# A two-layer compressed interaction network on 8 cores: ACT issues the half-swaps of chunks 0 to 2 on its own DMA queue, and chunks 1 and 2 get layer 2's factor from two Relus

## The chip, the cores and the metric

The kernel runs on one Trainium2 chip, on 8 of its cores. Each core takes 128 of the 1024 batch rows and no data passes between cores. The metric is device time in microseconds of the slowest core, so what counts is the core that ends last.

Engine names: PE is TensorE, DVE is VectorE, ACT is ScalarE, POOL is GpSimd, SP is SyncE, which computes nothing and only issues DMAs. Each engine runs its own instructions strictly in order and waits on semaphores.

## The reference

`x` has shape (1024, 32 fields, 64 dims). Each layer multiplies every hidden row with every field, and a 1x1 convolution sums the products:

```
z = einsum('bhd,bfd->bhfd', hidden, x)         # hidden = x in layer 1
y = relu(w @ z + b)                            # 128 output rows
layer 1: hidden, direct = y[:, :64], y[:, 64:] # hidden feeds layer 2
layer 2: direct = y
output  = concat(direct of both layers).sum(over the 64 dims)
```

All in float32.

## The kernel before

**Tiling.** A core's 128 batch rows x 64 dims are 8192 columns, cut in 16 chunks of 512. Layer 1 of a chunk takes 4 tiles of 128 product rows (the symmetric pairs are folded, the squares come as one more small matmul), layer 2 takes 16. Work goes in steps of two tiles: 2 steps for layer 1, 8 for layer 2. A step is one DVE multiply of a factor in PSUM (`row_ps` in layer 1, `hidden_ps` for the first four steps of layer 2, `swapped_ps` for the last four) with two tiles of rotated fields (`x_rot`), and matmuls of the product `z`.

**Kinds.** A step of kind N feeds `z` to PE as float32. In kinds P and V, ACT rounds `z` to `zh` (line 519), POOL (kind P) or DVE (kind V) subtracts to get `zl` (line 302), and PE takes three products, `zh,wh`, `zh,wl` (line 459) and later `zl,wh` (line 470). `z`, `zh` and `zl` are rings of 6 slots.

**Rounds.** Round r is 10 steps, at 0 to 9: the two layer-1 steps of chunk r+1, then the eight layer-2 steps of chunk r. Every engine walks the same list, and tables say after which step of a round a side job runs. On ACT: `copy_swapped` at 3, `copy_row` of chunk r+2 at 4, `relu_hidden` of chunk r+1 at 5, `relu_direct` at 7, `copy_hidden` at 8 (each behind that step's rounding). The only table entries for the order are constants written by hand.

**Layer 2's factor.** A chunk's 64 hidden rows must stand twice over 128 partitions, in `hidden_ps` and, with the quarters swapped, in `swapped_ps`. Chunk 0 gets `hidden_ps` by two Relus straight from the sums (line 535). From chunk 1 on, one Relu writes `hidden[0:64]` in SBUF (line 541), SP copies it to rows 64 to 127 by DMA (line 353), and `copy_hidden` brings all to PSUM (line 548). For every chunk SP then issues three more DMAs, the swap (lines 354 to 356), and ACT copies the result to `swapped_ps` (line 568).

**SP's order.** All DMAs stand on SP's one queue. In a round: the swap at 5; `move_squares` and `load_ahead` at 6, which holds `sq_parts` (after POOL's `sq_low`, line 671), the next `x_row` and four `x_rot` loads of 512 KB.

Of the kernel before, what the change touches and what calls it, by code (L numbers as in the profile page):

```python
# [27 lines left out]
P = 128  # L28
QUAD = 32
# [4 lines left out]
HID = SIZE // 2  # L34
C = 512
NCHUNK = CORE_BATCH * DIM // C
# [30 lines left out]
JOINED = "0100010000"  # L67

COPY_HIDDEN_AT = 8
MOVE_SQUARES_AT, COPY_SWAPPED_AT, RELU_HIDDEN_AT, RELU_DIRECT_AT, COPY_ROW_AT = 6, 3, 5, 7, 4  # L70

SQUARE_GROUP_AT = (7, 3)
# [101 lines left out]
def build(nc, x_rots, x_rows, x_own, x_first, w_first, w2, out_direct, out_top):  # L174
    with ExitStack() as ctx:
# [99 lines left out]

        def hiddens(chunk):

            return chunk + 2

        def group_chunks(g):  # L280

# [13 lines left out]
        def subtract(eng, step):  # L295

            eng.wait_ge(s_high, count(step.n + 1, SPLIT))

            if step.n >= RING:
                wait(eng, s_mmlow, count(step.n - RING + 1, SPLIT))  # L300
            from_z = z_ps[:, :] if step.kind == DVE else z[:, slot(step), :]
            eng.tensor_tensor(zl[:, slot(step), :], from_z, zh[:, slot(step), :].bitcast(F32),  # L302
                              ALU.subtract).then_inc(s_low[step.kind], 1)

        def sums_of_first(chunk):

# [4 lines left out]
        @block.sync  # L311
        def _(sp):
            def load_row(chunk):
                row = x_rows[bass.ds(chunk * P, P), :] if chunk else x_first[:, C:2 * C]
                sp.dma_start(x_row[:, chunk % XBUF, :], row).then_inc(s_row[chunk % XBUF], 16)

            def load_w1(i):
                at = slice(W1_AT[i], FIRST_W if i else W1_AT[1])
                sp.dma_start(raw_w1[:, at], w_first[:, at]).then_inc(s_w1[i], 16)

            def load_rot(chunk, g):
                to = x_rot[:, chunk % XBUF, g * PAIR:(g + 1) * PAIR, :].rearrange("p t c -> p (t c)")
                sp.dma_start(to, x_rots[bass.ds((chunk * GROUPS + g) * P, P), :]).then_inc(s_rot[chunk % XBUF][g], 16)

            def load_x_sq(g):

                wait(sp, s_sq_high, 2 * g)
                chunks = group_chunks(g)
                sp.dma_start(x_sq[0:len(chunks) * QUAD, :],
                             x_own[bass.ds(chunks[0] * QUAD, len(chunks) * QUAD), :])\  # L330
                  .then_inc(s_x_sq, 16)

            def move_squares(chunk):
                g, q = divmod(chunk - SQ_ALONE, SQ_GROUP)
                buf, rows = chunk % SQ_BUF, slice(q * QUAD, (q + 1) * QUAD)

                sp.wait_ge(s_sq_low, g + 1)
                sp.wait_ge(s_sqmm, chunk - SQ_BUF + 1)
                for quadrant, part in enumerate((sq_low, sq_high, sq_high)):
                    sp.dma_start(sq_parts[quadrant * QUAD:(quadrant + 1) * QUAD, buf, :].bitcast(F32),  # L340
                                 part[rows, g % SQ_BUF, :].bitcast(F32)).then_inc(s_sq_parts[buf], 16)

            def load_w2(i):
                at = slice(i * QUARTER, (i + 1) * QUARTER)
                sp.dma_start(raw_w2[:, at, :], w2[:, at, :]).then_inc(s_w2[i], 16)

            def swap(chunk):

                sp.wait_ge(s_hidden, chunk + 1)
                wait(sp, s_swapped_ps, chunk)  # L350
                if chunk:
                    wait(sp, s_hidden_ps, hiddens(chunk - 1))
                    sp.dma_start(hidden[HID:P, :], hidden[0:HID, :]).then_inc(s_doubled, 16)
                sp.dma_start(swapped[0:QUAD, :], hidden[QUAD:HID, :]).then_inc(s_swapped, 16)
                sp.dma_start(swapped[QUAD:QUAD + HID, :], hidden[0:HID, :]).then_inc(s_swapped, 16)
                sp.dma_start(swapped[QUAD + HID:P, :], hidden[0:QUAD, :]).then_inc(s_swapped, 16)


            def load_ahead(r):

                if r + 3 < NCHUNK:
                    sp.wait_ge(s_row_ps, r + 1)
                    if r < SQ_ALONE:
                        sp.wait_ge(s_sq, 2 * (r + 1))
                    load_row(r + 3)
                    for s in STEPS:
                        if (s.layer, s.chunk) == (2, r) and s.k in (HIDDEN_HALF, HIDDEN_HALF + 1):
                            sp.wait_ge(s_prod, s.n + 1)
                            load_rot(r + 3, s.group())
                for s in STEPS:  # L370
                    if (s.layer, s.chunk) == (2, r - 1) and s.k >= HIDDEN_HALF + 2:
                        sp.wait_ge(s_prod, s.n + 1)
                        load_rot(r + 2, s.group())
                if r == 0:
                    for g in range(2, GROUPS):
                        load_rot(2, g)

            sp.dma_start(x_base[:, :], x_first[:, 0:C]).then_inc(s_base, 16)
            load_row(0)
            load_w1(0)  # L380
            load_w1(1)
            load_row(1)
            load_rot(1, 0)
            load_rot(1, 1)
            load_w2(0)
            load_w2(1)
            load_w2(2)
            load_row(2)
            load_w2(3)
            load_x_sq(0)  # L390
            swap(0)
            for g in range(2):
                load_rot(2, g)
            for g in range(2, GROUPS):
                load_rot(1, g)
            for step in STEPS:
                if step.at == RELU_HIDDEN_AT and 0 <= step.round < NCHUNK - 1:
                    swap(step.round + 1)
                if step.at == MOVE_SQUARES_AT and 0 <= step.round < NCHUNK - 2:
                    move_squares(step.round + 2)  # L400
                    for g in range(1, GROUPS_SQ):
                        if step.round == squares_round(g) - 2:
                            load_x_sq(g)
                    load_ahead(step.round)


            sp.wait_ge(s_sum_direct, NCHUNK)
            sp.dma_start(out_direct, sum_direct[:, :]).then_inc(s_out, 16)
            sp.wait_ge(s_sum_top, CORE_BATCH)
            sp.dma_start(out_top, sum_top[:, :]).then_inc(s_out, 16)  # L410
            sp.wait_ge(s_out, 32)

        @block.tensor
        def _(pe):
# [3 lines left out]
            def high_part(step):  # L418
                y = sums_of(step)
                if step.first() and (step.layer, step.chunk) == (2, 1):  # L420

                    pe.wait_ge(s_hidden, 2)
                    pe.wait_ge(s_direct, 4)
                if step.first() and step.layer == 1 and step.chunk > 1:

                    pe.wait_ge(s_hidden_ps, hiddens(0))
                    pe.wait_ge(s_hidden, step.chunk)
                    pe.wait_ge(s_direct, 2 * step.chunk)
                if step.first() and step.layer == 2 and step.chunk >= Y2BUF:
# [78 lines left out]
        def _(act):  # L508
# [19 lines left out]
            def relu_hidden(chunk):  # L528
                y = sums_of_first(chunk)
                summed(1, chunk)  # L530

                if not chunk:
                    act.wait_ge(s_w1[1], 16)
                    for half in range(2):
                        act.activation(hidden_ps[half * HID:(half + 1) * HID, :], y[0:HID, :],  # L535
                                       ACT.Relu, bias=bias_of(1, slice(0, HID))).then_inc(s_hidden_ps, 1)

                wait(act, s_swapped, 48 * chunk)
                wait(act, s_doubled, 16 * (chunk - 1))
                wait(act, s_hidden_ps, hiddens(chunk - 1) if chunk else 0)  # L540
                act.activation(hidden[0:HID, :], y[0:HID, :], ACT.Relu, bias=bias_of(1, slice(0, HID)))\  # L541
                   .then_inc(s_hidden, 1)

            def copy_hidden(chunk):

                act.wait_ge(s_doubled, 16 * chunk)
                act.wait_ge(s_prod, hidden_half_done(chunk - 1))
                act.activation(hidden_ps[:, :], hidden[:, :], ACT.Copy).then_inc(s_hidden_ps, 1)  # L548

# [79 lines left out]
            copy_row(1)  # L629
            square_alone(1)  # L630
            relu_hidden(0)
            round_w2(0)
            relu_direct(0)
            for step in STEPS[T1 // PAIR:]:
# [10 lines left out]
                    copy_row(step.round + 2)  # L645
                if step.at == RELU_HIDDEN_AT and step.round < NCHUNK - 1:
                    relu_hidden(step.round + 1)
                if step.at == RELU_DIRECT_AT and step.round < NCHUNK - 1:
                    relu_direct(step.round + 1)
                if step.at == COPY_HIDDEN_AT and step.round < NCHUNK - 1:  # L650
                    copy_hidden(step.round + 1)
                for g in range(GROUPS_SQ):
                    if step.at == SQUARE_GROUP_AT[g > 0] and step.round == squares_round(g):
# [209 lines left out]
```

## Time and profile before

| | |
|---|---|
| median of 3 runs | 259.18 us (258.32 to 260.44) |
| the profiled execution | 258.69 us |
| its span (first to last instruction, slowest core) | 256.9 us |
| spans of the 8 cores | 252.3 to 256.9 us |
| busy on the slowest core | PE 96%, DVE 91%, POOL 88%, ACT 85% of the span |
| chain that ended last | PE 85%, DMA 5%, POOL 3%, ACT 3%, issue 3% |

A span of a core is from its first to its last instruction; the execution takes 1.8 us more than the slowest core's. Times of instructions are counted from each core's own start.

### The profile page before, as it was taken

Reading aid. Unit: us, or ns where it says so; the run is one execution under the profiler, and the core shown is the slowest. Engines: PE = TensorE matmul, PEld = TensorE weight load, DVE = VectorE, ACT = ScalarE, POOL = GpSimd, SP = SyncE. Lnnn points to the kernel's source line nnn. Section 1 sums busy time; section 2 is a strip of 40 time slices with the busy share of each in tenths; the row PEclk is TensorE's granted clock in tenths of the full one; section 3 lists DMA queues with packets and bytes.
Section 4 is the critical chain, followed back from the end, with each engine's and each line's share of the span. In section 5 each row is a group of like instructions: output and inputs, shape, how many; then the busy total and the mean of one; then the engine's idle time right before and its main releaser. Section 6 shows DMA issues by size and latency. Waiting matters only on the chain.

```text
span 256.9 us, 3450 instructions; the slowest of 8 cores (252.3 to 256.9 us)
## 1 busy us (share of the span) xinstructions
PE 247.8 (96%) x914; PEld 171.5 (67%) x914; DVE 232.5 (91%) x226; ACT 217.6 (85%) x479; POOL 227.0 (88%) x108
## 2 busy tenths in 40 slices
PE   8998999699999999999999999999999999999994
PEld 3434467377768777686768777787777777787662
DVE  3798798599999999999999999999999999996991
ACT  4477685889988999989997998989998997978872
POOL 0659799699969999999999999997899999998890
PEclk9999999999999999999999999999999999999999
DMA  6999578766659373585837684394937475602000
GB/s 143 267 263 274 146 183 267 201 245 164 275 96 366 77 280 137 142 328 98 362 84 238 212 253 170 73 375 95 362 90 294 143 205 213 212 28 64 5 0 10
DMA packets 18804, 47.78 MB, mean 186 GB/s; under 512 B 3232, under 2 KB 3360, under 8 KB 18784
## 3 DMA queue, kind: packets, MB, share of 16 engines
q1 hardware_dynamic: 18784, 47.56, 59.4%
q8 instruction: 7, 0.11, 0.2%
q14 instruction: 13, 0.11, 0.2%
HBM read 38.54 MB, written 0.10 MB: 150 GB/s over the span
## 4 chain that ended last, share of the span: by engine, by line
PE 85%; DMA 5%; POOL 3%; issue 3%; ACT 3%; SPq 0%; DVE 0%; ACTq 0%; POOLq 0%; DVEq 0%
PE y L459 40%; PE y L470 21%; PE y L449 19%; PE y L494 3%; DMA hidden<-hidden 3%; POOL zl L302 2%; DMA swapped<-hidden 2%; PE y L486 1%; ACT zh L519 1%; POOL w2l L679 1%; ACT hidden L541 1%; ACT hidden_ps L535 1%; ACT top L576 0%; POOL sq_low L671 0%; ACT top L584 0%
## 5 line engine op out<-in xcount | busy, mean ns | idle before, releaser
L302 POOL TENSOR_TENSOR zl<-z,zh 128x1024 fp32r<-128x1024 f32 x89 | 210.9, 2404 | 12.7 <-ACT zh L519 12.5
L519 ACT ACTIVATE zh<-z 128x1024 fp32r<-128x1024 f32 x89 | 94.0, 1069 | 8.8 <-DVE z L757 8.5
L459 PE MATMUL y<-zh,w2h 128*128 128x512 f32 x188 | 82.8, 440 | 3.4 <-ACT zh L519 3.4
L459 PE MATMUL y<-zh,w2l 128*128 128x512 f32 x188 | 73.8, 392 | 0.0
L757 DVE TENSOR_TENSOR z<-swapped_ps,x_rot 128x1024 f32<-128x1024 f32 x56 | 65.9, 1215 | 0.6 <-ACT swapped_ps L568 0.6
L757 DVE TENSOR_TENSOR z<-hidden_ps,x_rot 128x1024 f32<-128x1024 f32 x52 | 62.5, 1216 | 4.3 <-ACT hidden_ps L548 3.7
L449 PE MATMUL y<-z,raw_w 128*128 128x512 f32 x136 | 63.7, 592 | 0.0
L470 PE MATMUL y<-zl,w2h 128*128 128x512 f32 x188 | 56.0, 397 | 0.0
L459 PEld LDWEIGHTS y<-zh,w2h 128*128 128x128 f32 x188 | 35.3, 188 | 19.7 <-issue 8.8
L302 DVE TENSOR_TENSOR zl<-z_ps,zh 128x1024 fp32r<-128x1024 f32 x33 | 40.2, 1218 | 3.9 <-ACT zh L519 3.9
L459 PEld LDWEIGHTS y<-zh,w2l 128*128 128x128 f32 x188 | 35.4, 188 | 11.6 <-issue 5.0
L470 PEld LDWEIGHTS y<-zl,w2h 128*128 128x128 f32 x188 | 35.3, 188 | 9.3 <-issue 1.4
L449 PEld LDWEIGHTS y<-z,raw_w 128*128 128x128 f32 x136 | 25.7, 189 | 19.7 <-issue 17.1
L519 ACT ACTIVATE zh<-z_ps 128x1024 fp32r<-128x1024 f32 x33 | 34.2, 1035 | 3.7 <-DVE z_ps L757 3.5
L576 ACT ACTIVATE top<-y,raw_w 128x64 f32<-128x64 f32 x120 | 36.0, 321 | 0.4
L576 ACT ACTIVATION_READ_ACCUMULATOR top<-y,raw_w 128x1 f32 x120 | 25.8, 215 | 0.0
L757 DVE TENSOR_TENSOR z<-row_ps,x_rot 128x1024 f32<-128x1024 f32 x19 | 23.1, 1218 | 2.6 <-DMA x_rot<-x_rots 1.6
L459 PE MATMUL y<-zh,w1h 128*128 128x512 f32 x56 | 23.7, 424 | 0.5 <-ACT zh L519 0.5
L459 PE MATMUL y<-zh,w1l 128*128 128x512 f32 x56 | 21.9, 392 | 0.0
L757 DVE TENSOR_TENSOR z_ps<-hidden_ps,x_rot 128x1024 f32<-128x1024 f32 x12 | 14.7, 1226 | 2.5 <-ACT hidden_ps L548 2.4
L757 DVE TENSOR_TENSOR z_ps<-row_ps,x_rot 128x1024 f32<-128x1024 f32 x13 | 15.9, 1225 | 0.1
L556 ACT ACTIVATE direct<-y,raw_w 64x256 f32<-64x256 f32 x32 | 15.1, 470 | 0.8
(40 smaller groups left out, 172.3 us busy)
## 6 DMA issues: line engine op xcount, KB each, us to landing
x_rot<-x_rots SPq DMA_DIRECT2D x60, 512.0 KB, 6.2
x_row<-x_rows SPq DMA_DIRECT2D x15, 256.0 KB, 3.9
swapped<-hidden SPq DMA_DIRECT2D x32, 64.0 KB, 2.0
swapped<-hidden SPq DMA_DIRECT2D x16, 128.0 KB, 2.4
hidden<-hidden SPq DMA_DIRECT2D x15, 128.0 KB, 2.2
sq_parts<-sq_high SPq DMA_DIRECT2D x28, 64.0 KB, 2.0
raw_w<-w SPq DMA_DIRECT2D x4, 256.0 KB, 11.8
sq_parts<-sq_low SPq DMA_DIRECT2D x14, 64.0 KB, 1.9
```

Source lines behind the costliest of these rows:

```text
L302: eng.tensor_tensor(zl[:, slot(step), :], from_z, zh[:, slot(step), :].bitcast(F32), ALU.subtract).then_inc(s_low[step.kind], 1)
L449: mm = pe.matmul(y, w[:, step.k * PAIR + j, :], z[:, slot(step), j * C:(j + 1) * C], start=step.first() and j == 0, stop=step.layer == 2 a ...
L459: mm = pe.matmul(y, w[:, step.k * PAIR + j, :], zh[:, slot(step), j * C:(j + 1) * C], start=step.first() and j == 0 and w is wh, stop=Fals ...
L470: mm = pe.matmul(sums_of(step), wh[:, step.k * PAIR + j, :], zl[:, slot(step), j * C:(j + 1) * C], start=False, stop=step.layer == 2 and s ...
L486: pe.matmul(sums_of_first(chunk), wq[:, int(chunk >= SQ_ALONE), :], sq_parts[:, chunk % SQ_BUF, :], start=False, stop=True, skip_group_che ...
L494: pe.matmul(y2[:, Y2BUF - 1, :], zeros[:, :], nothing, start=True, stop=True)
L519: act.activation(zh[:, slot(step), :], from_z, ACT.Copy).then_inc(s_high, 1)
L535: act.activation(hidden_ps[half * HID:(half + 1) * HID, :], y[0:HID, :], ACT.Relu, bias=bias_of(1, slice(0, HID))).then_inc(s_hidden_ps, 1)
L541: act.activation(hidden[0:HID, :], y[0:HID, :], ACT.Relu, bias=bias_of(1, slice(0, HID)))\
L556: act.activation(direct[half * HID:(half + 1) * HID, :], y[HID:P, half * C // 2:(half + 1) * C // 2], ACT.Relu, bias=bias_of(1, slice(HID, ...
L576: act.activation(top[:, cols], y2[:, chunk % Y2BUF, cols], ACT.Relu, bias=bias_of(2, slice(0, P)), accum_out=sum_top[:, n:n + 1]).then_inc ...
L757: dve.tensor_tensor(to, factor, x_rot[:, b, g * PAIR:g * PAIR + tiles, :], ALU.mult).then_inc(s_prod, len(together))
```

## The change

`swap` becomes a function of the issuing engine. For chunks 0, 1 and 2 ACT calls it itself, right behind its Relu of that chunk (chunk 0 ahead of the rounding of `w2`, chunks 1 and 2 at step 5 of rounds 0 and 1); from chunk 3 on SP does, as before. For chunks 1 and 2 the DMA `hidden<-hidden` and the copy `copy_hidden` are gone: two Relus write both halves of `hidden_ps` from the sums, which needs the earlier chunk's use of `hidden_ps` to be over (`s_prod`). With no wait left ahead of them, SP's four `x_rot` loads that stood behind the swap of chunk 0 are issued at the start, one of them ahead of `x_sq`.

```diff
+HALVED = 3
@@ def hiddens(chunk)
-            return chunk + 2
+            return 2 * min(chunk + 1, HALVED) + max(chunk + 1 - HALVED, 0)
@@
+        def swap(eng, chunk):
+            eng.wait_ge(s_hidden, chunk + 1)
+            wait(eng, s_swapped_ps, chunk)
+            if chunk >= HALVED:
+                eng.wait_ge(s_hidden_ps, hiddens(chunk - 1))
+                eng.dma_start(hidden[HID:P, :], hidden[0:HID, :]).then_inc(s_doubled, 16)
+            eng.dma_start(swapped[0:QUAD, :], hidden[QUAD:HID, :]).then_inc(s_swapped, 16)
+            eng.dma_start(swapped[QUAD:QUAD + HID, :], hidden[0:HID, :]).then_inc(s_swapped, 16)
+            eng.dma_start(swapped[QUAD + HID:P, :], hidden[0:QUAD, :]).then_inc(s_swapped, 16)
@@ SP
+            load_rot(2, 0)
             load_x_sq(0)
-            swap(0)
-            for g in range(2):
-                load_rot(2, g)
+            load_rot(2, 1)
@@
                 if step.at == RELU_HIDDEN_AT and 0 <= step.round < NCHUNK - 1:
-                    swap(step.round + 1)
+                    if step.round + 1 >= HALVED:
+                        swap(sp, step.round + 1)
@@ ACT, relu_hidden(chunk)
                 if not chunk:
                     act.wait_ge(s_w1[1], 16)
+                elif chunk < HALVED:
+                    act.wait_ge(s_prod, hidden_half_done(chunk - 1))
+                if chunk < HALVED:
                     for half in range(2):
                         act.activation(hidden_ps[half * HID:(half + 1) * HID, :], y[0:HID, :],
@@ ACT
             relu_hidden(0)
+            swap(act, 0)
             round_w2(0)
@@
                     relu_hidden(step.round + 1)
+                    if step.round + 1 < HALVED:
+                        swap(act, step.round + 1)
@@
-                if step.at == COPY_HIDDEN_AT and step.round < NCHUNK - 1:
+                if step.at == COPY_HIDDEN_AT and HALVED <= step.round + 1 < NCHUNK:
                     copy_hidden(step.round + 1)
```

ACT from the Relu of chunk 1 to the first rounding behind it; before:

```order
L620 ACTIVATE w2h<-raw_w2 128x512
L541 ACTIVATE hidden<-y2,raw_w1 64x512
L620 ACTIVATE w2h<-raw_w2 128x512
L556 ACTIVATE direct<-y2,raw_w1 64x256 x2
L613 ACTIVATE sq<-x_sq 128x512
L614 ACTIVATE sq_high<-x_sq 128x512
L548 ACTIVATE hidden_ps<-hidden 128x512
L519 ACTIVATE zh<-z 128x1024 x2
```

and now:

```order
L626 ACTIVATE w2h<-raw_w2 128x512
L540 ACTIVATE hidden_ps<-y2,raw_w1 64x512 x2
L547 ACTIVATE hidden<-y2,raw_w1 64x512
L314 DMA swapped<-hidden 32x512
L315 DMA swapped<-hidden 64x512
L316 DMA swapped<-hidden 32x512
L626 ACTIVATE w2h<-raw_w2 128x512
L562 ACTIVATE direct<-y2,raw_w1 64x256 x2
L619 ACTIVATE sq<-x_sq 128x512
L620 ACTIVATE sq_high<-x_sq 128x512
L521 ACTIVATE zh<-z 128x1024 x2
```

The copy with its wait for the DMA is gone from ahead of the roundings; two Relus and three DMA issues stand in their place, further up. It is the same for chunk 2, ahead of the roundings of steps 6 and 7 of round 1.

SP from the first load of `x_sq` to the loads of round 0; before:

```order
L329 DMA x_sq<-x_own 128x512
L354 DMA swapped<-hidden 32x512
L355 DMA swapped<-hidden 64x512
L356 DMA swapped<-hidden 32x512
L323 DMA x_rot<-x_rots 128x1024 x4
L353 DMA hidden<-hidden 64x512
L354 DMA swapped<-hidden 32x512
L355 DMA swapped<-hidden 64x512
L356 DMA swapped<-hidden 32x512
L340 DMA sq_parts<-sq_low 32x512
```

and now:

```order
L336 DMA x_rot<-x_rots 128x1024
L342 DMA x_sq<-x_own 128x512
L336 DMA x_rot<-x_rots 128x1024 x3
L353 DMA sq_parts<-sq_low 32x512
```

Seven issues that waited for ACT's Relus are gone from SP, and no `x_rot` load waits behind them.

## Rows read from the trace of the kernel before

**Rows 1.** Span and granted TensorE clock of three of the cores

```profile
core 0: 256.9 us, clock 1.000
core 1: 252.3 us, clock 1.000
...
core 7: 254.8 us, clock 1.000
```

**Rows 2.** Core 0: length, busy us of PE, PEld, DVE, ACT, POOL, clock, DMA

```profile
60.00:100.00 40.00, 40.00 (x159) 29.61 (x158) 39.40 (x38) 37.37 (x83) 37.95 (x17) 1.00 0.63 211
```

**Rows 3.** ACT on core 0: start us, us, line, operation, [idle before <-releaser]

```profile
13.22 1.32 ACT L535 ACTIVATE hidden_ps<-y,raw_w 64x512 f32<-64x512 f32 x2 [0.52 <-PE y L449]
14.48 0.67 ACT L541 ACTIVATE hidden<-y,raw_w 64x512 f32<-64x512 f32 x1
16.37 0.63 ACT L620 ACTIVATE w2h<-raw_w 128x512 fp32r<-128x512 f32 x1 [1.22 <-DMA raw_w<-w]
...
20.85 0.60 ACT L568 ACTIVATE swapped_ps<-swapped 128x512 f32<-128x512 f32 x1 [1.26 <-DMA swapped<-hidden]
...
23.50 0.69 ACT L541 ACTIVATE hidden<-y,raw_w 64x512 f32<-64x512 f32 x1
24.09 0.62 ACT L620 ACTIVATE w2h<-raw_w 128x512 fp32r<-128x512 f32 x1
...
26.25 0.61 ACT L614 ACTIVATE sq_high<-x_sq 128x512 fp32r<-128x512 f32 x1
...
37.56 0.68 ACT L541 ACTIVATE hidden<-y,raw_w 64x512 f32<-64x512 f32 x1
...
45.79 0.60 ACT L548 ACTIVATE hidden_ps<-hidden 128x512 f32<-128x512 f32 x1 [3.34 <-DMA hidden<-hidden]
```

**Rows 4.** ACT on core 7, the same columns

```profile
15.28 0.67 ACT L541 ACTIVATE hidden<-y,raw_w 64x512 f32<-64x512 f32 x1
...
29.98 0.60 ACT L548 ACTIVATE hidden_ps<-hidden 128x512 f32<-128x512 f32 x1 [3.70 <-DMA hidden<-hidden]
...
38.37 0.68 ACT L541 ACTIVATE hidden<-y,raw_w 64x512 f32<-64x512 f32 x1
```

**Rows 5.** ACT on core 1: Relu and copy of chunk 2, first rounding of round 2

```profile
35.92 0.68 ACT L541 ACTIVATE hidden<-y,raw_w 64x512 f32<-64x512 f32 x1
...
40.69 0.61 ACT L548 ACTIVATE hidden_ps<-hidden 128x512 f32<-128x512 f32 x1
...
43.32 1.09 ACT L519 ACTIVATE zh<-z 128x1024 fp32r<-128x1024 f32 x1
```

**Rows 6.** PE on core 1: first layer-1 matmul and step 3 of round 2

```profile
45.13 0.40 PE L459 MATMUL y<-zh,w1h 128*128 128x512 f32 x1
...
49.92 1.88 PE L449 MATMUL y<-z,raw_w 128*128 128x512 f32 x4
```

**Rows 7.** SP on core 0: DMA issues, start us, us

```profile
15.18 0.60 SPq L354 DMA_DIRECT2D swapped<-hidden  x1
...
17.09 2.21 SPq L323 DMA_DIRECT2D x_rot<-x_rots  x4
...
31.03 0.53 SPq L315 DMA_DIRECT2D x_row<-x_rows  x1
...
38.82 2.25 SPq L354 DMA_DIRECT2D swapped<-hidden  x1
```

**Rows 8.** POOL on core 0: the subtraction of the squares

```profile
27.86 1.26 POOL L671 TENSOR_TENSOR sq_low<-sq,sq_high 128x512 fp32r<-128x512 f32 x1
```

**Rows 9.** ACT on core 3: copy of chunk 3's row, Relu of chunk 2

```profile
35.25 0.60 ACT L592 ACTIVATE row_ps<-x_row 128x512 f32<-128x512 f32 x1 [0.75 <-DMA x_row<-x_rows]
36.69 0.67 ACT L541 ACTIVATE hidden<-y,raw_w 64x512 f32<-64x512 f32 x1
```

**Rows 10.** Landing times on core 0 of the DMAs of tile hidden

```profile
DMA to landing us min/median/max: 2.0/2.3/7.5
```

**Rows 11.** Landing times on core 0 of the DMAs of tile x_row

```profile
DMA to landing us min/median/max: 3.5/3.9/12.0
```

More of the change, by code:

```diff
@@ L345, in load_w2 @@
                 sp.dma_start(raw_w2[:, at, :], w2[:, at, :]).then_inc(s_w2[i], 16)
[L347 to L356, printed above, removed]
             def load_ahead(r):
@@ L420, in high_part @@
                 if step.first() and (step.layer, step.chunk) == (2, 1):
+                    pe.wait_ge(s_hidden_ps, hiddens(1))
                     pe.wait_ge(s_hidden, 2)
@@ L424, in high_part @@
                 if step.first() and step.layer == 1 and step.chunk > 1:
-                    pe.wait_ge(s_hidden_ps, hiddens(0))
+                    pe.wait_ge(s_hidden_ps, hiddens(min(step.chunk, HALVED) - 1))
                     pe.wait_ge(s_hidden, step.chunk)
@@ L538, in relu_hidden @@
                 wait(act, s_swapped, 48 * chunk)
-                wait(act, s_doubled, 16 * (chunk - 1))
-                wait(act, s_hidden_ps, hiddens(chunk - 1) if chunk else 0)
+                if chunk > HALVED:
+                    act.wait_ge(s_doubled, 16 * (chunk - HALVED))
+                    act.wait_ge(s_hidden_ps, hiddens(chunk - 1))
                 act.activation(hidden[0:HID, :], y[0:HID, :], ACT.Relu, bias=bias_of(1, slice(0, HID)))\
@@ L544, in copy_hidden @@
             def copy_hidden(chunk):
-                act.wait_ge(s_doubled, 16 * chunk)
+                act.wait_ge(s_doubled, 16 * (chunk - HALVED + 1))
                 act.wait_ge(s_prod, hidden_half_done(chunk - 1))
```

## The prediction, made before the changed kernel ran

> **What bounds the kernel now.** I read the list of cores first, because the metric is the slowest of them: spans run from 252.3 us (core 1) to 256.9 us (core 0) with the same granted clock [rows 1]. The same program differs by 4.6 us, so something at its start or end depends on luck. Then the busy time by stage: from 60 us on PE is busy without a gap, at granted clock 1.00, while POOL and DVE have 2.05 and 0.6 us left in 40 [rows 2]. Whatever differs between cores happens before that.
>
> The timeline of ACT shows it. On core 0 the copy of chunk 2's hidden rows waits 3.34 us for the DMA `hidden<-hidden` [rows 3]; on core 1 the same copy waits for nothing [rows 5]. Core 7 waited 3.70 us for that of chunk 1 [rows 4]. The DMA takes 2.3 us as a rule and 7.5 at worst [rows 10], behind the big loads on the one queue: SP's issue of the next DMA was itself held 2.25 us [rows 7].
>
> How a stall there becomes time can be read off PE's native step 3 of round 2. On core 1 it starts at 49.92 [rows 6], 14.00 after the Relu of chunk 2 at 35.92 [rows 5], and 252.3 - 49.92 = 202.4 us are left to the end. Core 7 agrees: 38.37 [rows 4] + 14.00 + 202.4 = 254.8, its span [rows 1]. So the end of a core is the Relu of chunk 2 (call it L), plus 14.00, plus what PE is held up in round 1, plus 202.4. On core 0: 37.56 [rows 3] + 14.00 + 202.4 = 253.96, and the other 2.9 of its 256.9 us are the price of the 3.34 us wait. The change therefore has 2.9 us to win at chunk 2 on core 0, and up to 3.7 at chunk 1 on core 7.
>
> **What it costs on ACT.** The waits go, but ACT gets the work. No DMA is issued by ACT in this trace. The nearest rows are SP's issues of the very same three DMAs: from 15.18 to 17.09, when the next thing starts, so 1.91 us for three [rows 7]. ACT can't issue ahead either: the swap waits for ACT's own Relu, 0.70 us from its start (14.48 to 15.18) [rows 3, 7]. From below the price may be near 0, if ACT's sequencer hands DMAs over as quickly as it does other instructions; from above it is the 2.25 us of the one issue that found its queue full [rows 7]. I take 1.91 us per swap, since the source, target and size are the same. Per chunk the two extra Relus cost 1.26 us (13.22 to 14.48) [rows 3], and the copy that goes gives back 0.53.
>
> A rule of the Trainium skill speaks for the lower end: "DMA: Bandwidth & Descriptors", section "Issuing engines are not separate DMA queues", calls the sequencer's time for an issue usually small relative to the DMA itself. SP's 0.60 us for a DMA that lands within 2.3 us is not small [rows 7, 10]; by the rows the sum is 259.1, by the rule it is rival B below.
>
> **Core 7, step by step.** It is the one to follow, because its chunk 0 is late (Relu at 15.28 [rows 4] against 14.48 on core 0 [rows 3]) and it now has no wait that would hide the new work.
>
> Chunk 0. 15.28 + 0.70 + 1.91 = 17.89 for the first rounding of `w2`. On core 0 that begins at 16.37 and ACT is free for `swapped_ps` at 20.85 - 1.26 = 19.59, 3.22 later; from the start of that copy to the Relu of chunk 1 it is 2.65 (20.85 to 23.50) [rows 3]. So ACT comes to `swapped_ps` at 21.11 and to chunk 1's Relus at 23.76. The last of the three DMAs is issued at 17.3 and has 3.8 us to land; by the usual 2.3 [rows 10] it is there. On core 0 the same sum gives 20.3, 0.5 sooner than now, since there the wait of 1.26 us pays for it [rows 3].
>
> Chunk 1. 23.76 + 1.26 + 0.70 + 1.91 = 27.63, then the rest of `w2`, `direct` and both squares, 2.77 (24.09 to 26.86) [rows 3]: `sq_high` ends at 30.40. Here what hid behind the hidden copy's wait comes to the front. POOL's `sq_low` needs it and takes 1.26 [rows 8], to 31.66; SP issues the squares and then `x_row` of chunk 3 1.91 later (29.12, the end of `sq_low`, to 31.03) [rows 7, 8], at 33.57; it lands 3.9 later [rows 11], at 37.47; and from the copy of that row to the Relu of chunk 2 it is 1.44 (core 3: 35.25 to 36.69, where that copy did wait 0.75 us for its DMA) [rows 9]. L = 38.91. Without that wait the chain would be the present one: from the start of the copy `hidden_ps` 8.39 to L (29.98 to 38.37) [rows 4], less the copy's 0.53, from 30.35: 38.2. I take 38.9. So L on core 7 goes from 38.37 to 38.9: the 3.70 us wait is gone and a little more than it is in its place.
>
> Chunk 2. From L to the first rounding of round 2, `zh` at 43.32 on core 1 [rows 5], ACT runs without a break: 7.40 us. It gets 1.26 + 1.91 + 0.10 (the wait for its own Relu) - 0.53 = 2.74 more. That rounding ended at 44.41 and PE used it at 45.13 [rows 5, 6], a slack of 0.72, so PE is held up 2.0 us. The roundings of steps 6, 7 and 9 come late as well, but they have slacks of 1.0 us and more and are inside these 2.0. POOL has its next work later too, and stays just ahead of PE. Core 0's present price at this place is 2.9, so here the change wins 0.9.
>
> End of core 7: 38.9 + 14.00 + 2.0 + 202.4 = 257.3. Core 0 by the same steps: `swapped_ps` at 20.3, chunk 1's Relus at 22.97, L at 38.1, end 256.5, 0.4 better than now. Core 1, now at 252.3 because it met no long wait, gives up most of its lead. The cores draw together, and the slowest hardly moves.
>
> Removed at no gain: SP's seven issues. The early `x_rot` loads are not waited for. The later ones come 1.5 to 2 us later behind `sq_low`, and the products that need them stand a round further on. `x_sq` comes one 512 KB load later and is needed some 1.6 us behind 27.63 on core 7. If that cover is gone ACT waits there.
>
> The profiled execution lies 1.8 us over its slowest core's span and 0.5 below the median of the three. 257.3 + 1.8 = **259.1 us**. I give it as the median too, since the late DMAs that made the slowest core now and then slower are off the path.
>
> **Rivals.**
>
> A, the forecast: an issue costs ACT what it costs SP. 259.1; with `x_row` landing early or late and the draw of the first loads, 257.6 to 260.6.
>
> B, issuing is nearly free on ACT (0.3 us per swap). Then on core 7 the first swap costs 0.5 beyond now, the Relus of chunk 1 come at 23.1, `sq_high` ends at 23.1 + 1.26 + 0.70 + 0.30 + 2.77 = 28.1, L at 36.6, and PE is held up 2.74 - 1.61 - 0.72 = 0.4: 36.6 + 14.0 + 0.4 + 202.4 = 253.4, so 255.2. For it speaks only that SP is another engine, and the rule named above; against it the rows of SP, none of which is under 0.5 us an issue [rows 7].
>
> C, the other side: the swap of chunk 0 lands late. SP's four `x_rot` loads, 2 MB, which now stand behind it, are ahead of it in time. If ACT's queue gets no turn until they have moved, the swap lands as late as the worst SBUF copy, 7.5 us after its issue [rows 10]: 24.8 in place of 21.1, and all behind it slips 3.7, to 262.8. It decides from a landing of 6.5 us on. Against it: two queues ought to share the DMA engines, and these copies are small.
>
> The Trainium skill is against C: in "DMA: Bandwidth & Descriptors", section "Queues, rings and completion order", each DMA engine goes round its queues packet by packet. No row here shows two queues at work; by it the swap lands as in A.
>
> D, the change doesn't do what it says: the waits for `hidden<-hidden` stay in another form, as `x_row` or `swapped_ps` waits on several cores, and nothing is won at chunk 2 either: 260.0.
>
> **How the numbers follow.** A 0.58, B 0.24, C 0.10, D 0.08. Within 1% (2.6 us, about what a measurement of this kernel can tell from no change) lie nearly all of A and D, and a part of B in which an issue costs 0.3 us each. Faster by over 1% (under 256.6) is B's main part and a sliver of A: 0.24. Slower by over 1% (over 261.8) is C and a sliver of A: 0.12. Within: 0.64. The range takes A and D whole and most of B, whose price is the largest unknown: 255.0 to 261.0; C and B's far end are left out.
>
> **What the profile after would show.** ACT has three DMA issues of some 0.6 us behind each of its first three Relus (right: A; 0.1 us: B). No wait of ACT for `hidden<-hidden` at chunks 1 and 2. The swap of chunk 0 lands within 3.8 us (else C). `row_ps` in round 1 waits some 0.7 us for `x_row` on late cores. The Relu of chunk 2 at 38 to 39 us, PE idle some 2 us in round 1 before the roundings of its steps 6 to 9 and of round 2, and no idle PE after. The spans of the cores lie within 2 us. The prediction is wrong if ACT's issues are short, or if the remainder after step 3 of round 2 is not 202.4 us, as when POOL, with 5% left, can't keep up with a PE that is ahead of it.

## The result: slower by 2.7%, where no change was forecast

| | before | changed |
|---|---|---|
| median | 259.18 us (258.32 to 260.44, 3 runs) | 266.02 us (265.49 to 267.08, 4 runs) |
| ratio, 95% interval | | 1.027 (1.022 to 1.032) |
| profiled execution | 258.69 us | 265.62 us |
| spans of the cores | 252.3 to 256.9 us | 257.8 to 263.8 us |

The forecast was 259.1 us and the range ended at 261.0. In some runs the cores of one die show a lower clock and take several per cent longer (a fourth run of the kernel before took 279.40 us); such runs are left out here and from every ratio below.

The slowest core is now core 3. Its ACT from the Relu of chunk 0 on (start us, us, engine and line, operation, idle before and its releaser; `ACTq` is ACT's own DMA issue) answers to [rows 3] and [rows 4]:

```profile
14.15 0.67 ACT L547 ACTIVATE hidden<-y,raw_w 64x512 f32<-64x512 f32 x1
14.85 0.59 ACTq L314 DMA_DIRECT2D swapped<-hidden  x1
15.47 0.76 ACTq L315 DMA_DIRECT2D swapped<-hidden  x1
16.25 0.60 ACTq L316 DMA_DIRECT2D swapped<-hidden  x1
16.90 0.63 ACT L626 ACTIVATE w2h<-raw_w 128x512 fp32r<-128x512 f32 x1 [2.08 <-issue]
...
24.94 0.60 ACT L574 ACTIVATE swapped_ps<-swapped 128x512 f32<-128x512 f32 x1 [4.80 <-DMA swapped<-hidden]
...
27.58 1.33 ACT L540 ACTIVATE hidden_ps<-y,raw_w 64x512 f32<-64x512 f32 x2
...
31.38 0.63 ACT L626 ACTIVATE w2h<-raw_w 128x512 fp32r<-128x512 f32 x1 [1.86 <-issue]
...
42.30 0.60 ACT L598 ACTIVATE row_ps<-x_row 128x512 f32<-128x512 f32 x1 [1.68 <-DMA x_row<-x_rows]
...
43.74 1.32 ACT L540 ACTIVATE hidden_ps<-y,raw_w 64x512 f32<-64x512 f32 x2
```

The three issues of chunk 0 take 0.6 to 0.8 us each, those of chunk 1 0.5 to 0.6, near the price taken from SP. For chunk 2 they took more. This is ACT on core 7, the core that the prediction followed, with the DMA engines 97% busy:

```profile
42.15 0.55 ACTq L314 DMA_DIRECT2D swapped<-hidden  x1
42.72 1.18 ACTq L315 DMA_DIRECT2D swapped<-hidden  x1
43.93 1.21 ACTq L316 DMA_DIRECT2D swapped<-hidden  x1
```

These three took 2.99 us; on the eight cores it is 1.83 to 2.99, and 1.78 to 1.82 for chunk 1.

No wait for `hidden<-hidden` is left at chunks 1 and 2. In its place stands a wait of 4.80 us for the swap of chunk 0, whose last DMA was issued at 16.25 and landed at 24.9, 8.7 us later (6.5 to 8.7 us on the eight cores). On the eight cores ACT's wait is 2.6 to 4.8 us; before it was 0 to 2.4 (1.26 on core 0 [rows 3]).

The DMA queues of core 3 in two stretches of 2 us, from 17 and from 19 us (packets, MB, share of the 16 DMA engines; q1 is SP's, q10 ACT's):

```profile
q1 hardware_dynamic: 227, 0.64, 100.5%
q10 hardware_dynamic: 4, 0.01, 1.1%
```

```profile
q1 hardware_dynamic: 175, 0.58, 83.6%
q10 hardware_dynamic: 86, 0.14, 20.4%
```

The swap is 176 packets. Until 19 us, over 4 us after its first issue, 4 packets of it have moved, while SP's loads keep the engines full; from 19 to 21 us it gets a third of the packets.

What PE makes of it, by stage on core 3 (length, then busy time of PE, PEld, DVE, ACT, POOL, the granted clock, DMA share and GB/s):

```profile
20.00:27.00 7.00, 2.64 (x8) 1.15 (x7) 2.12 (x4) 2.20 (x5) 3.29 (x2) 0.85 0.57 202
27.00:36.00 9.00, 8.82 (x19) 5.01 (x20) 8.30 (x8) 7.01 (x12) 6.62 (x5) 0.73 0.13 29
...
46.00:49.20 3.20, 0.00 (x0) 0.00 (x0) 3.20 (x4) 1.06 (x2) 0.00 (x0) 0.95 0.96 290
49.20:52.00 2.80, 2.75 (x7) 2.18 (x8) 0.76 (x2) 2.72 (x9) 2.73 (x2) 0.50 1.07 294
52.00:60.00 8.00, 8.00 (x32) 5.95 (x31) 5.95 (x7) 7.13 (x19) 8.00 (x4) 0.98 0.74 258
60.00:100.00 40.00, 40.00 (x157) 29.32 (x156) 39.23 (x37) 37.56 (x89) 37.84 (x18) 1.00 0.55 170
```

PE stands idle twice, behind the late swap and, from 46 us, behind ACT's issues for chunk 2 (the last of them ended at 48.01, the rounding that PE waited for began at 48.14). After each idle stretch its clock is down: a mean of 0.73 from 27 to 36, and 0.50, the lower level of 1.2 GHz, from 49.2 to 52. From 60 us on it is as in [rows 2]. PE's first matmuls behind the two stalls, and native step 3 of round 2 (answers to [rows 6]):

```profile
27.18 0.77 PE L461 MATMUL y<-zh,w2h 128*128 128x512 f32 x1 [4.54 <-ACT zh L521]
...
49.25 0.80 PE L461 MATMUL y<-zh,w2h 128*128 128x512 f32 x1 [3.34 <-ACT zh L521]
49.84 0.63 PE L461 MATMUL y<-zh,w2l 128*128 128x512 f32 x1
...
57.07 0.40 PE L461 MATMUL y<-zh,w1h 128*128 128x512 f32 x1
...
61.39 1.02 PE L451 MATMUL y<-z,raw_w 128*128 128x512 f32 x2
```

From 61.39 to the end are 202.4 us, as before, and so it is on each of the eight cores. So all the loss is ahead of that step.

### The profile page after: what moved, and what is told of

Its sections match the earlier page's. It is cut to its first block, busy times and chain, and to the rows that moved or that the text cites. A ratio compares the mean times of both kernels' runs of the same rounds, so it can differ in the third digit from the quotient of the medians.

```text
span 263.8 us, 3446 instructions; the slowest of 8 cores (257.8 to 263.8 us)
## 1 busy us (share of the span) xinstructions
PE 250.1 (95%) x914; PEld 174.0 (66%) x914; DVE 232.9 (88%) x226; ACT 219.8 (83%) x481; POOL 227.0 (86%) x108
## 4 chain that ended last, share of the span: by engine, by line
PE 84%; DMA 5%; ACT 4%; ACTq 2%; issue 1%; POOL 1%; SPq 1%; DVE 0%; POOLq 0%; DVEq 0%
PE y L461 41%; PE y L472 20%; PE y L451 20%; DMA swapped<-hidden 3%; PE y L496 3%; DMA x_row<-x_rows 2%; ACT hidden_ps L540 1%; ACT zh L521 1%; PE y L488 1%; ACTq L315 1%; ACT hidden L547 1%; SPq L353 1%; ACTq L314 1%; ACTq L316 1%; POOL sq_low L680 0%
## 5 line engine op out<-in xcount | busy, mean ns | idle before, releaser
L461 PE MATMUL y<-zh,w2h 128*128 128x512 f32 x188 | 85.0, 452 | 8.5 <-ACT zh L521 8.5
L461 PE MATMUL y<-zh,w2l 128*128 128x512 f32 x188 | 74.8, 398 | 0.0
L451 PE MATMUL y<-z,raw_w 128*128 128x512 f32 x136 | 64.7, 599 | 0.0
L461 PEld LDWEIGHTS y<-zh,w2h 128*128 128x128 f32 x188 | 36.1, 192 | 24.3 <-issue 12.5
L461 PEld LDWEIGHTS y<-zh,w2l 128*128 128x128 f32 x188 | 36.2, 193 | 12.2 <-issue 5.5
```

The costliest lines, as they stand in the source:

```text
L451: mm = pe.matmul(y, w[:, step.k * PAIR + j, :], z[:, slot(step), j * C:(j + 1) * C], start=step.first() and j == 0, stop=step.layer == 2 a ...
L461: mm = pe.matmul(y, w[:, step.k * PAIR + j, :], zh[:, slot(step), j * C:(j + 1) * C], start=step.first() and j == 0 and w is wh, stop=Fals ...
```

## The experiments

All ratios are to the kernel before, run on the same chip; differences between two runs are differences of such ratios. Three theories for where the time went: (1) the swap of chunk 0 lands late, since the four `x_rot` loads are in front of it; (2) ACT's own work, nine issues and four Relus; (3) a second queue gets poor turns beside large loads, whenever these were issued.

**The changed kernel with the loads held back to ACT's Relu.**

```diff
-            load_rot(2, 0)
             load_x_sq(0)
-            load_rot(2, 1)
+            sp.wait_ge(s_hidden, 1)
+            for g in range(2):
+                load_rot(2, g)
```

> The changed kernel, but SP again holds the four x_rot loads back until ACT's first Relu is done, and x_sq goes ahead of them; ACT still issues the swaps of chunks 0 to 2. Theory 1 (the loss is the swap of chunk 0 landing late because the four early x_rot loads, 2 MB, are already in front of it at the DMA engines): the swap lands within 4 us of its last issue, ACT's wait for it falls from 2.6 to 4.8 us to under 1, and the time is about 259 us, the sum of the prediction. Theory 2 (the loss is ACT's own work: nine issues and four more Relus): nothing changes, about 266. Theory 3 (a second queue gets poor turns beside the large loads, whenever they were issued): the swap still takes 6 us or more and the time stays at 263 to 266.

Measured: 1.028 (1.023 to 1.034), no better than the changed kernel. ACT's wait for the swap is 2.8 to 4.5 us. On core 4:

```profile
15.74 0.58 ACTq L314 DMA_DIRECT2D swapped<-hidden  x1
16.35 0.61 ACTq L315 DMA_DIRECT2D swapped<-hidden  x1
16.99 0.92 ACTq L316 DMA_DIRECT2D swapped<-hidden  x1
```

```profile
15.73 3.12 SPq L336 DMA_DIRECT2D x_rot<-x_rots  x4
```

Both queues are handed their work at the same moment, and the swap lands 8.7 us after its last issue. Theory 1 is too narrow: the loads need not be ahead. In the kernel before, the same loads were issued behind the swap on the same queue (15.18 and 17.09 [rows 7]), and ACT waited 0 to 2.4 us for it. That order protects the swap in part, and a queue of its own takes this away: the run below in which only the swaps of chunks 1 and 2 are ACT's keeps the order, and comes to 1.012 in place of 1.028.

**The Relus alone, all swaps and loads on SP as before.**

```diff
             load_x_sq(0)
+            swap(sp, 0)
...
-                    if step.round + 1 >= HALVED:
-                        swap(sp, step.round + 1)
+                    swap(sp, step.round + 1)
```

> Only the Relu half of the change: chunks 1 and 2 get hidden_ps by two Relus, all swaps are issued by SP where they stood before, and the loads stand as before. Theory 1: the two waits for hidden<-hidden are gone and nothing comes in their place; on core 7 of the trace before the Relu of chunk 2 would come at about 36, PE is not held up in round 1, and the time is about 255 us, faster than before by 1.5%. Theory 2, as far as it blames the Relus: 259 or more.

Measured: 0.987 (0.980 to 0.994), some 255.8 us. All cores end within 251.4 to 253.3 us; the page of the slowest, core 6:

```profile
span 253.3 us, 3446 instructions; the slowest of 8 cores (251.4 to 253.3 us)
...
PE 247.0 (98%) x914; PEld 171.7 (68%) x914; DVE 232.6 (92%) x226; ACT 219.0 (86%) x481; POOL 227.0 (90%) x108
```

PE is busy 98% of the span (before 96%), and in round 1 its longest wait is 0.27 us. ACT still waits 0.4 to 1.05 us there for the row of chunk 3 on four cores. This half of the change is a gain. Theory 2 doesn't hold for the Relus.

**The kernel before with the loads ahead of the swap, one queue.**

```diff
+            load_rot(2, 0)
             load_x_sq(0)
-            swap(0)
-            for g in range(2):
-                load_rot(2, g)
+            load_rot(2, 1)
             for g in range(2, GROUPS):
                 load_rot(1, g)
+            swap(0)
```

> The kernel before with one edit: the four x_rot loads stand ahead of the swap of chunk 0 on SP's queue, in the order of the changed kernel. Theory 1: the swap of chunk 0 lands 7 to 9 us after its issue, ACT waits 3 to 5 us for it on every core, and the time rises to about 262 us with no work added to ACT. Theories 2 and 3: no change, 259.

Measured: 1.018 (1.013 to 1.024). ACT waits 6.7 to 8.3 us for the swap, more than was expected, with no work added to it. The early loads alone cost 1.8%. With the same loads ahead, ACT's own queue shortens the wait to 2.6 to 4.8 us (the changed kernel): it is better than standing behind 2 MB in one queue, and worse than standing ahead of them.

**Relus, and the swaps of chunks 1 and 2 on ACT; chunk 0 and the loads as before.**

```diff
             load_x_sq(0)
+            swap(sp, 0)
...
-            swap(act, 0)
```

> Relus as in the changed kernel and the swaps of chunks 1 and 2 issued by ACT, but the swap of chunk 0 and the loads behind it on SP as before. Against the run with the Relus alone it differs in six DMA issues on ACT. By the sum of the prediction they delay the Relu of chunk 2 by 1.9 us and hold PE up some 2 us in round 1: 258 to 259 us, so 3 to 4 us more than the Relus alone. If an issue on ACT costs nothing on the path, both runs are the same, about 255.

Measured: 1.012 (1.006 to 1.018), 2.5% or 6.5 us over the Relus alone, where 3 to 4 were expected (by the intervals of both runs the difference is 4.2 to 8.9 us). Spans go from 255.0 to 261.8 us. Core 1, on which the clock stayed up, ends at 255.0; by the prediction's sum, from its first Relu of chunk 2 at 36.3, it would be 36.3 + 14.0 + 2.0 + 202.4 = 254.7. Core 0 reached that Relu only at 41.0, behind waits of 2.47 us for the swap of chunk 0 and 1.79 us for the row of chunk 3. From there the sum gives 259.4 and the span is 261.8: its PE stood for 3.15 us and had a clock of 0.74 from 40 to 50 us.

**Only after the swap has landed are the loads issued** (the first run with this wait in place of the other).

```diff
-            sp.wait_ge(s_hidden, 1)
+            sp.wait_ge(s_swapped, 48)
```

> As the run with the loads held back till the Relu (swap of chunk 0 on ACT's queue), but SP holds the four x_rot loads back until that swap has landed. If a second queue loses only to large loads that are handed over beside it, the swap now lands within about 4 us of its last issue, ACT waits under 1.5 us for it, and the time comes to that of the run with the swaps of chunks 1 and 2 alone on ACT, 262 to 263 us. If ACT's queue is slow by itself, the landing stays at 7 us or more and the time at 266.

Measured: 1.014 (1.009 to 1.019). ACT waits for the swap on no core. Core 1, the slowest:

```profile
16.92 0.60 ACTq L316 DMA_DIRECT2D swapped<-hidden  x1
...
20.18 0.62 ACT L627 ACTIVATE w2h<-raw_w 128x512 fp32r<-128x512 f32 x1
20.82 0.60 ACT L575 ACTIVATE swapped_ps<-swapped 128x512 f32<-128x512 f32 x1
...
41.35 3.22 ACTq L316 DMA_DIRECT2D swapped<-hidden  x1
```

The queue is not slow by itself: without new loads beside it the swap is in place within 3.9 us of its last issue. The time is near that of the run before this one, as expected, but it is made up in another way. No core waits for the swap, but ACT's issues for chunk 2 took longer, 2.05 to 4.58 us on the eight cores. On core 1 one of them took 3.22 us, PE stood for 4.15 us, and the core ended at 261.3.

**One swap on ACT at a time**, each against the Relus alone.

```diff
-                    swap(sp, step.round + 1)
+                    if step.round + 1 != 2:
+                        swap(sp, step.round + 1)
...
+                    if step.round + 1 == 2:
+                        swap(act, step.round + 1)
```

> The run with the Relus alone, plus the swap of chunk 2 on ACT and nothing else. By the prediction's sum three issues there hold PE up 2.0 us in round 1: about 257.8 us against 255.8 of the Relus alone. If the sum missed what a stall does to the clock PE is granted, it is more: 259.

> The run with the Relus alone, plus the swap of chunk 1 on ACT and nothing else. By the sum three issues ahead of the squares delay everything behind by 1.9 us: 257.7 us. If the late row of chunk 3, which SP issues behind POOL's subtraction of the squares, costs what the traces of the other runs show, 1 us more on the slow cores: 258.5 to 259.

Measured: chunk 2's 0.999 (0.996 to 1.002), so 1.2% or 3.1 us over the Relus alone; chunk 1's (the same edit with 1 for 2) 0.995 (0.992 to 0.998), 0.8% or 2.1 us. Each difference is known to some 1.9 us only, so both agree with the 2.0 of the sum, and the extra of the first is not shown. Together they are 5.2 us of the 6.5 measured with both.

**Only chunk 0's swap on ACT, loads early** (the changed kernel with the others back on SP).

```diff
-                    if step.round + 1 >= HALVED:
-                        swap(sp, step.round + 1)
+                    swap(sp, step.round + 1)
...
-                    if step.round + 1 < HALVED:
-                        swap(act, step.round + 1)
```

> The changed kernel with the swaps of chunks 1 and 2 back on SP: ACT issues only that of chunk 0, and the four x_rot loads are early. The changed kernel costs 2.7% against before and the run with ACT's swaps of chunks 1 and 2 alone 1.2%, the Relus alone give 1.3%. If the two parts add up, the swap of chunk 0 with the early loads costs 2.7 - 1.2 = 1.5%, 3.9 us, over the Relus alone, and this kernel comes to 259.5 to 260 us, the same as before. If ACT's issues matter only once the start is late, it is near 256; if the late start is the whole loss, near 266.

Measured: 1.006 (1.003 to 1.009), 1.9% or 4.9 us over the Relus alone, with waits of 2.7 to 4.1 us for the swap. The parts add up within their intervals: -1.3% for the Relus, +1.9% here, +2.5% for the other two swaps make 3.1, against 2.7 measured.

**The Relus for chunk 1 alone, and for all chunks.**

```diff
-HALVED = 3
+HALVED = 2        # and, in the second run, NCHUNK
```

> The Relus alone, but for chunk 1 only; chunk 2 goes through SBUF and hidden<-hidden as before. If both waits for hidden<-hidden were worth what the trace before said (2 to 3.7 us at either chunk, on different cores), the run lies half way: about 257.5 us. If one of the two is the whole gain, it is 255.8 or 259.

> The Relus alone, for all chunks from 1 to 15. Each further round gives ACT 1.26 us for two Relus and takes the copy's 0.53, 0.73 us more in 14.3, of which ACT has 0.95 left. If that fits, the time stays at 255.8 us; if ACT's roundings come too late for PE in the rounds where they were just in time, it grows by up to 13 x 0.7 = 9 us, 256 to 265.

Measured: 1.005 (1.001 to 1.008) and 1.008 (1.005 to 1.012). For chunk 1 alone nothing is won: the wait moves on. The copy of chunk 2 now waits 2.2 to 3.3 us for `hidden<-hidden` on all eight cores, where before it waited 2.0 to 3.3 on four of them. On its slowest core, core 2:

```profile
36.84 0.60 ACT L598 ACTIVATE row_ps<-x_row 128x512 f32<-128x512 f32 x1 [1.95 <-DMA x_row<-x_rows]
38.28 0.67 ACT L547 ACTIVATE hidden<-y,raw_w 64x512 f32<-64x512 f32 x1
45.38 0.60 ACT L554 ACTIVATE hidden_ps<-hidden 128x512 f32<-128x512 f32 x1 [2.21 <-DMA hidden<-hidden]
```

For all chunks it is 2.1% over the Relus for two chunks, and the loss is in the later rounds: behind native step 3 of round 2, 207.3 to 207.8 us are left on the eight cores, in place of 202.4. So ACT's 0.73 us more per round don't fit. Only a part shows as waits: PE on the slowest core stands for 0.43 us from 60 to 100 us, behind ACT's rounding, where in [rows 2] it had no gap.

**Versions that beat both.** The Relus alone, with the row of chunk 3 issued ahead of the squares in round 0; and that with `x_sq` behind the swap of chunk 0.

```diff
+                    if not step.round:
+                        row_ahead(0)      # load_row(3) with its waits
                     move_squares(step.round + 2)
...
-            load_x_sq(0)
             swap(sp, 0)
+            load_x_sq(0)
```

> The Relus alone, and in round 0 SP issues the row of chunk 3 ahead of the squares instead of behind POOL's subtraction of them. In the run with the Relus alone ACT waits 0.4 to 1.05 us for that row on five of eight cores, among them the two slowest. If these waits are on the path, 255.0 us, 0.3% better than the Relus alone; if they are covered, the same.

> The Relus alone with the row of chunk 3 ahead of the squares, and the load of x_sq (256 KB) behind the swap of chunk 0 on SP's queue instead of ahead of it. ACT waits up to 2.2 us for that swap in the run with the Relus alone; 256 KB less ahead of it land it about 1 us sooner. If that wait sets the slow cores: 254.5 us, 0.2 to 0.4% under the run with the row ahead. If it is covered: the same, 255.1.

Measured: 0.985 (0.980 to 0.990) and 0.983 (0.980 to 0.987). The row's waits are gone and the cores of the first end within 251.2 to 252.7 us, but neither is told apart from the Relus alone by its interval.

## Why the prediction was wrong

**Right.** What bounds the kernel: the stalls of the first 50 us, which end in native step 3 of round 2 with 202.4 us left. It held on all eight cores of the changed kernel. The price of an issue on ACT, 0.6 us, taken from SP's rows, for chunks 0 and 1; the Relus' price; the waits for `hidden<-hidden` gone; the wait for the row of chunk 3 in their place on slow cores, though with 1.4 to 1.7 us on three of them where 0.7 was forecast.

**The step that failed** is the landing of the swap of chunk 0: "has 3.8 us to land; by the usual 2.3 [rows 10] it is there". It took 8.7 us on core 3 and at least 6.5 on every core, and ACT waited 2.6 to 4.8 us. The 2.3 us were the median over all rounds, and in those the DMA engines have pauses (a share of 0.63 from 60 to 100 us [rows 2]); from 17 to 19 us they had none. The right rows were at hand: the very same swap had made ACT wait 1.26 us on core 0 with its loads behind it [rows 3], and the change puts 2 MB in front. Rival C named this mechanism and got a chance of 0.10, on the argument that two queues ought to share the engines and that these copies are small. Its price of 262.8 was still 3.2 us short: it kept the sum's other terms. The Trainium skill says in "DMA: Bandwidth & Descriptors", section "Queues, rings and completion order", that an engine goes round its queues packet by packet. The rows agree that both queues move at once (175 and 86 packets from 19 to 21 us). What the prediction drew from it, that the swap lands as in A, did not hold: only 4 of its packets moved in the 2 us before.

**The rest of the miss, on core 3.** Its span is 263.8 against the 257.3 of the sum for core 7. It began 1.1 us earlier (14.15 against 15.28). The swap cost 5.0: `swapped_ps` at 24.94, where the sum for this core has 14.15 + 0.70 + 1.91 + 3.22 = 19.98. The row of chunk 3 cost 1.0: from the Relus of chunk 1 to those of chunk 2 are 16.16 us in place of 15.15; the row was issued at 37.49, within 0.1 us of where the sum has it, and landed 4.8 us later and not 3.9. From those Relus to step 3 of round 2 are 17.65 in place of 16.0, so 1.65 more. -1.1 + 5.0 + 1.0 + 1.65 = 6.5.

What the 1.65 us are is seen beside core 2 of the same run, whose PE stood for only 1.20 us and kept a clock of 1.00. Its PE from the same matmul to the same step:

```profile
44.93 0.50 PE L461 MATMUL y<-zh,w2h 128*128 128x512 f32 x1 [1.20 <-ACT zh L521]
...
56.23 1.02 PE L451 MATMUL y<-z,raw_w 128*128 128x512 f32 x2
```

That is 11.30 us; on core 3 it is 12.14 (49.25 to 61.39), 0.84 more, with 2.8 us of it at the low clock, where a matmul takes 0.63 us in the records and not 0.40. So it is on all cores: 11.3 us on the three whose clock stayed at 1.00 there, 12.1 to 12.4 on the five with a mean of 0.90 to 0.91 from the Relus of chunk 2 to that step. From the Relus to that first matmul core 3 took 5.51 us and core 2 5.02, 0.49 more; ACT's three issues between them took 2.31 and 1.84. The 0.32 left is core 2's own excess over 16.0. The prediction had no term for the clock, though PE was to stand idle 2 us, and though in the trace before cores 2 and 4 had a mean of 0.991 and 0.992, with PE waits of 1.95 and 2.92 us; [rows 1] shows three cores at 1.000. It took 1.91 us for the issues of every swap; on core 7 those of chunk 2 took 2.99.

**Rival B** (free issues) is refuted by the issues' own rows. **Rival D** saw the waits for `swapped_ps` and `x_row` that came, but not their cause. The waits for `hidden<-hidden` were worth what was said, 2.9 us on the core that sets the time: the run with the Relus alone is 3.4 us better than before. What ate it were the late swap of chunk 0 (+1.9% with ACT's issues for it) and the swaps of chunks 1 and 2 on ACT (+2.5%).

**Still open.** Why ACT's queue moves almost nothing in its first 4 us beside the loads is not shown; nor is why some issues of chunk 2 take 1.2 us and more when others take 0.6 with the DMA engines as full (core 2 of the changed kernel). That the low clock costs some 0.8 us on core 3 is read from rows of cores side by side, and not from a run that changes the clock alone.

## What to carry to other kernels

In these runs a small transfer on the path was protected by its place in the queue ahead of the large loads; a queue of its own gave that up, and holding the loads back until it had landed brought it back. An issue took 0.6 us on ACT as on SP, and up to 3.2 us beside large loads, so leave it to the engine that computes nothing unless the issuer has slack in just that stretch. When two halves of a change are independent, price them apart: here one was worth -1.3% and the other +4%.

## What the runs showed of the hardware

- Two DMA queues fed at once: the swap of 176 packets got 4 packets through in the 2 us in which the other queue moved 227, then 86 against 175. It landed 6.5 to 8.7 us after its last issue, against at most 3.9 without new loads beside it, and 9.8 behind the same loads on one queue (core 4 of that run, 16.61 to 26.36).
- The issue of a DMA of 64 or 128 KB on ACT: 0.53 to 0.62 us for chunk 1 of the changed kernel, up to 1.29 for chunk 2, with the DMA engines 97 to 100% busy, and 3.22 on core 1 of the run that holds the loads back until the swap has landed. ACT ran nothing else meanwhile.
- TensorE's clock after a stall: 3.2 us without a matmul on core 3 were followed by 2.8 us at 0.50 of full clock; with PE back at work it was 0.98 from 52 to 60 us and 1.00 from there. The same matmuls took 12.1 to 12.4 us on the cores where it fell and 11.3 where it did not. The length of the stall alone does not tell which: core 6 of the run with the loads held back to the Relu stood for 2.91 us and kept 1.00 behind it, and core 7 of the run with chunk 2's swap on ACT stood for 1.77 us and fell to a mean of 0.90. On the kernel with the Relus alone, where PE's longest wait from 20 us on is 1.52 us, the mean clock of no core is under 0.998.
